# Splitting the first gate and up step of a fused layer norm, attention and feed-forward kernel into halves

## What was changed

The order in which the first rows and weights are loaded, the order of statistics and normalization of tiles 1 and 2, and the order of the first casts are altered. ScalarE runs one small copy on an unused place before its first real work, so that the table load comes there. Step (0,0) is computed as two parts of two row tiles each (256 columns, the same weight blocks loaded once per part), and the transposes of tiles 2 and 3 stand between the parts. Gate of part 1 ends before the event that ScalarE waits for, and up of part 1 before that of VectorE, as before the step's whole.

```diff
--- before.py
+++ after.py
@@ -65,7 +65,7 @@
 def norm_order():
 
 
-    order = [("st", 0), ("st", 1), ("no", 0), ("st", 2), ("no", 1), ("st", 3), ("no", 2), ("no", 3),
+    order = [("st", 0), ("st", 1), ("no", 0), ("no", 1), ("st", 2), ("st", 3), ("no", 2), ("no", 3),
              ("st", 4), ("st", 5), ("no", 4), ("st", 6), ("no", 5)]
     x = 7
     for qb in range(4):
@@ -437,9 +437,11 @@
                     s.dma_start(out=out_h[t * 128:(t + 1) * 128, hf * 512:(hf + 1) * 512],
                                 in_=sum_of(t)[:, hf * 512:(hf + 1) * 512]).then_inc(s_ol, 16)
 
-            for x in range(4):
-                load_rows(x)
+            load_rows(0)
+            load_rows(1)
             load_first_gate_up(0)
+            load_rows(2)
+            load_rows(3)
             load_first_gate_up(1)
             for x in range(4, 8):
                 load_rows(x)
@@ -788,11 +790,12 @@
                 a.activation(out=wgu[:, hb, half, :, :].rearrange("p c h -> p (c h)"),
                              in_=wgi[hb][:, half, :], func=AF.Copy).then_inc(s_wc, 1)
 
+            a.wait_ge(s_half, 1)
+            a.activation(out=rs[:, 0:8], in_=half[:], func=AF.Copy)
+
             for w in ORDER:
                 if w[0] == "x":
                     x = w[1]
-                    if x == 3:
-                        cast(0, 0)
                     a.wait_ge(s_tt, x + 1)
                     if x < 16:
                         dst = xnq[:, x, :, :]
@@ -808,8 +811,10 @@
                     a.activation(out=dst.rearrange("p c q -> p (c q)"),
                                  in_=tr[:, (x % 2) * 1024:(x % 2 + 1) * 1024],
                                  func=AF.Copy).then_inc(s_te, 1)
+                    if x == 1:
+                        cast(0, 0)
+                        cast(0, 1)
                     if x == 3:
-                        cast(0, 1)
                         cast(1, 0)
                         cast(1, 1)
                     if x == 7:
@@ -931,6 +936,25 @@
                                    start=(c == 0), stop=(c == DC - 1))
                 ins.then_inc(s_su, 1)
 
+            def first_step():
+
+
+                lo = set_at(0)
+                for part in range(2):
+                    if part == 1:
+                        transpose_tile(2)
+                        transpose_tile(3)
+                    t.wait_ge(s_te, 2 * part + 2)
+                    for half_of, done in ((0, s_sg), (1, s_su)):
+                        t.wait_ge(s_wc, half_of + 1)
+                        to = lo + half_of * 512 + part * 256
+                        for c in range(DC):
+                            ins = t.matmul(ps[:, to:to + 256], wgu[:, 0, half_of, c, :],
+                                           xnq[:, 2 * part:2 * part + 2, c, :],
+                                           start=(c == 0), stop=(c == DC - 1))
+                        if part == 1:
+                            ins.then_inc(done, 1)
+
             def product(k, n):
                 lo = set_at(n)
                 t.wait_ge(s_wqk, 32)
@@ -974,7 +998,10 @@
 
             for w in ORDER:
                 if w[0] == "x":
-                    transpose_tile(w[1])
+                    if w[1] not in (2, 3):
+                        transpose_tile(w[1])
+                elif w == ("f", 0, 0):
+                    first_step()
                 elif w[0] == "f":
                     gate_up(w[1], w[2], STEP[w])
                 elif w[0] == "w":
```

## The computation

```python
xn = layernorm(x)                       # x: (2, 8192, 1024) f32
q, k, v = xn @ Wq, xn @ Wk, xn @ Wv     # (1024, 1024) each
s = softmax(causal(q @ k.T) / sqrt(1024)) @ v
h = silu(xn @ w_gate.T / 127) * (xn @ w_up.T / 127)   # int32 weights, 1024 -> 3072
g = silu(h @ w_down.T / 127)                          # 3072 -> 1024
out = x + s * g
```

## Baseline

| what | value |
|---|---|
| time, median of 3 | 1229.55 us (1229.12 to 1229.86) |
| profiled execution | 1232.77 us |
| its span, slowest core (core 2) | 1231.2 us |
| spans of the 8 cores | 1220.1 to 1231.2 us |
| granted TensorE clock of the cores | 0.990 to 0.995 of full |
| TensorE matmul busy | 1179.3 us, 96% of the span |
| VectorE, ScalarE, GpSimd busy | 479.7, 341.3, 93.0 us |
| chain of waits that ended last | 94% TensorE |

### Its profile

One profiled execution on the slowest core, in us unless ns is written; L12 is line 12 of the kernel. 1 busy time (PEld: TensorE's weight loads), 2 busy tenths in 40 slices (PEclk: granted clock), 3 DMA queues, 4 the chain that ended last, 5 costly groups with the idle time before them and its releaser, 6 DMA issues.

```text
span 1231.2 us, 18828 instructions; the slowest of 8 cores (1220.1 to 1231.2 us)
## 1 busy us (share of the span) xinstructions
PE 1179.3 (96%) x6232; PEld 570.0 (46%) x6304; DVE 479.7 (39%) x730; ACT 341.3 (28%) x498; POOL 93.0 (8%) x166
## 2 busy tenths in 40 slices
PE   4899499999999999999999999999999999999997
PEld 2444244444444444444444444444444444444443
DVE  5553144344442122321212334443444444444445
ACT  3422122222222211111113332333233233332331
POOL 2221011111120000110000000000000000000000
PEclk9899799999999999999999999999999999999999
DMA  8679998546643481744424455132024034254531
GB/s 283 220 208 183 187 253 193 151 121 183 202 103 77 86 163 52 256 121 128 129 95 112 87 162 148 50 77 78 26 78 120 26 87 129 78 145 150 159 120 69
DMA packets 63597, 163.01 MB, mean 132 GB/s; under 512 B 7184, under 2 KB 7184, under 8 KB 61712
## 3 DMA queue, kind: packets, MB, share of 16 engines
q1 hardware_dynamic: 58752, 138.73, 38.0%
q0 software_dynamic: 4752, 23.07, 11.4%
HBM read 134.51 MB, written 50.33 MB: 150 GB/s over the span
## 4 chain that ended last, share of the span: by engine, by line
PE 94%; another core or an unknown queue 2%; ACT 1%; issue 1%; DVE 1%; DMA 0%; DVEq 0%; SPq 0%; ACTq 0%
PE ps L1045 19%; PE ps L1018 19%; PE ps L922 13%; PE ps L969 13%; PE ps L929 13%; PE ps L955 5%; PE ps L1069 4%; PE pst L1029 2%; PE ps L940 2%; PE pst L904 2%; ACT xnq L808 1%; PE pst L1057 1%; DMA xst<-xq 0%; DVE bn L631 0%
## 5 line engine op out<-in xcount | busy, mean ns | idle before, releaser
L1018 PE MATMUL ps<-kbuf,qt 128*128 128x512 bf16 x1088 | 246.4, 379 | 0.0
L1045 PE MATMUL ps<-xbuf,pT 128*128 128x512 bf16 x1036 | 238.6, 379 | 4.0 <-DVE oacc L738 1.3
L922 PE MATMUL ps<-xnq,wgu_b 128*128 128x512 bf16 x768 | 186.5, 387 | 19.6 <-DVE hact L673 15.7
L929 PE MATMUL ps<-xnq,wgu_b 128*128 128x512 bf16 x768 | 184.0, 383 | 0.0
L969 PE MATMUL ps<-wd_b,hact 128*128 128x512 bf16 x752 | 164.9, 379 | 2.2 <-DVE hact L673 1.4
L1018 PEld LDWEIGHTS ps<-kbuf,qt 128*128 128x128 bf16 x1088 | 106.0, 98 | 126.4
L871 ACT ACTIVATE pT<-pst 128x1024 bf16<-128x1024 bf16 (+1 forms) x72 | 70.3, 977 | 326.3 <-PE pst L1029 326.3
L1045 PEld LDWEIGHTS ps<-xbuf,pT 128*128 128x128 bf16 x1088 | 103.4, 98 | 112.8 <-issue 1.4
L673 DVE TENSOR_TENSOR hact<-silu,ps 128x512 bf16<-128x512 bf16 x96 | 65.8, 687 | 206.6 <-PE ps L929 205.5
L696 DVE TENSOR_REDUCE mx<-ps 128x1 f32<-128x1024 f32 (+1 forms) x72 | 83.9, 1166 | 110.8 <-PE ps L1018 109.2
L922 PEld LDWEIGHTS ps<-xnq,wgu_b 128*128 128x128 bf16 x768 | 74.9, 99 | 107.5 <-issue 25.1
(11 more groups left out here) (50 smaller groups left out, 628.1 us busy)
## 6 DMA issues: line engine op xcount, KB each, us to landing
xst<-xo SPq DMA_DIRECT2D x48, 512.0 KB, 5.2
kbuf<-kT_s SPq DMA_DIRECT2D x64, 256.0 KB, 4.4
xbuf<-xn_s SPq DMA_DIRECT2D x64, 256.0 KB, 4.2
xn_s<-xnr SPq DMA_DIRECT2D x48, 256.0 KB, 5.4
kT_s<-kst SPq DMA_DIRECT2D x48, 256.0 KB, 5.6
wgu_b<-wgu POOLq DMA_DIRECT2D x20, 512.0 KB, 8.9
xst<-xq SPq DMA_DIRECT2D x16, 512.0 KB, 15.1
xres<-xq SPq DMA_DIRECT2D x16, 512.0 KB, 5.3
```

What stands on the lines that cost most here:

```text
L922: ins = t.matmul(ps[:, lo:lo + 512], wgu[:, hb % WG, 0, c, :], xnq[:, 4 * qb:4 * qb + 4, c, :], start=(c == 0), stop=(c == DC - 1))
L929: ins = t.matmul(ps[:, lo + 512:lo + 1024], wgu[:, hb % WG, 1, c, :], xnq[:, 4 * qb:4 * qb + 4, c, :], start=(c == 0), stop=(c == DC - 1))
L1018: ins = t.matmul(sc[:, 512 * i:512 * (i + 1)], qt[grp][:, tile % 4, c, :], kbuf[slot][:, :, c, :], start=(c == 0), stop=(c == DC - 1))
L1045: ins = t.matmul(ps[:, 2048 + hf * 512:2048 + (hf + 1) * 512], pT[:, n % 2, 4 * i + jj, :], xbuf[slot][:, jj, hf * 512:(hf + 1) * 512], st ...
```

## Forecast, written ahead of the run

TensorE was taken to bound the kernel, but loads the first 40 us. A front gain of 0.6 to 1 us, nearly all lost waiting, left net 0 to 0.3 us of 1229.55: forecast 1229.3 us, range 1227.2 to 1231.0.

## Timing with the edit

The kernel needs nearly the same time, 0.18% more.

| | before | after |
|---|---|---|
| time, median of 18 runs each | 1229.14 us | 1231.72 us |
| profiled execution, its span (slowest core) | 1232.77, 1231.2 us | 1231.81, 1230.2 us |
| ratio of after to before | | 1.0018, 95% interval 1.0010 to 1.0027 |

Runs in which one die ran at a lower clock are left out of the ratio. The change makes the kernel slower by about 2.2 us.

A forecast was written before the change was run, and what follows sets the result against it.

The forecast's parts named there:

- TensorE's early gain would be lost in the wait for step (3,0): First 40 us: 0.6 to 1 us gained in front, nearly all given to the wait before step (3,0).
- nine tiles: Load queue: tile 8 lands behind nine tiles and four weight loads, the same bytes in both orders.
- the start at 39.50 stays: Start of step (3,0), hung on tile 8's load: unchanged at 39.50 us, to within about 0.3 us on some cores.
- net 0 to 0.3 us of gain: Whole kernel: what remains of the front's gain after the wait, 0 to 0.3 us of 1229.55.
- The half-clock spell: TensorE at 40 to 50 us, clock 0.73: longer idle before could add 3.5 us at half clock, costing 1.7 us.
- A change within 0.2%: Whole kernel: time within 0.2% of before, chance 0.74; faster by more 0.17, slower 0.09.

## Looking back

### Why the prediction was wrong

**That TensorE's early gain would be lost in the wait for step (3,0)**, its fourth step, was right. The first product starts 3 to 4 us earlier with the change, but weights 2 and tile 8 land when they did, because the same bytes stand ahead of them in the queue (eight row tiles and four weight loads; the prediction counts nine tiles, and nothing hangs on it). Step (3,0) starts at 38.82 us on the mean of the eight cores in both traces. Putting the old load order back into the changed kernel moved neither that start (38.6 us) nor the time (1.0018 of before, as the change itself).

**The step that failed: "the start at 39.50 stays", and so the end stays, net 0 to 0.3 us of gain.** The sum stopped at 40 us. It took the 1190 us behind that as fixed, and they aren't. Near 136 us TensorE stands still for 5 to 16 us, for a 256 KB store that took 63 us to land on the slowest core while casting loads filled the DMA engines, and comes back at half clock. The page before had it in the line of the gate matmuls (19.6 us idle, 15.7 of it for VectorE's product) and in the slice from 123 to 154 us, where PE is at 4 tenths and its clock at 7. Neither was read. This wait is unequal between cores, and the slowest core is one with a long wait.

**The main cause of the outcome lies at this wait: the loss is there with it and gone without it.** The loss arises with more than one early change: seven added matmuls near 15 to 20 us in the unchanged kernel, with every step, load and cast as before, cost 0.28%, and the split of the first step into halves alone 0.20%. And with the wait taken away, by issuing one 4 MB load at 49 us in place of 90, the unchanged kernel, the changed one and the one with the seven matmuls take 0.9896, 0.9894 and 0.9898 of the time before. In numbers of the cores: the mean span of a core is 0.9 to 1.5 us longer with the change (1224.3 us, against 1222.8 to 1223.4), the slowest core of a run 2.2 us; the rest is spread. The standard deviation of a core's span is 3.3 us with the change, 2.5 without it, and 1.0 to 1.2 once the wait is gone.

**The half-clock spell**, named as the strongest way to slower (1231.3 us), came near in the time, and that was in part luck: the spell in 40 to 50 us does not give the loss by itself. It stays when the wait at 136 us is taken away, and then the changed kernel is as fast as the unchanged one. But it may well be one link. Taking it away from both kernels by 14 matmuls in TensorE's idle time made them alike (1.0004 and 1.0008 of before, mean spans 1221.8 and 1221.9 us), although the wait at 136 us was still there. So the loss goes when either is gone. The half-clock time over the whole span, 2 x (1 - clock) x span, grew with the change from 15.8 us (50 runs) to 17.4 (14 runs) on the mean of the cores, worth 0.8 us at most, since part of it lies in waits.

**What stays open** is how some microseconds of earlier activity reach a wait 100 us later. That the wait itself grows is not shown: its mean over the cores is 10.3 us before, 10.9 with the change, 12.0 with the halves alone and 10.3 with the seven early matmuls, one trace of each, and cores of one trace differ by more than that. Nor does the lateness of TensorE explain it. Within a run lateness goes with more than itself: over 64 cores (eight kernels that have the wait), a core that ended step (2,3), the fifteenth, near 89 us, 1 us later than the mean of its eight had a span 3.3 us longer, with a correlation of 0.49 for the part beyond the lateness itself. But between kernels it is otherwise: the mean time at which step (2,3) ends is 88.89 us before and 89.04 with the change, and 88.36 with the old load order in the changed kernel, whose mean span was 1.1 us longer than before all the same. The range (1227.2 to 1231.0) missed the median of 1231.72 because it took the stretch behind 50 us as fixed and left out the scatter of the slowest of eight unequal cores. A change within 0.2% had been given a chance of 0.74, and that held, narrowly, with 1.0018.

### What to carry to other kernels

A gain that a wait swallows need not be neutral. Before writing "the rest stays", look through the whole span for the next large single wait and ask whether it is the same on all cores; where it isn't, the slowest core is set there, and a small shift ahead of it can change which core that is and by how much. Here that wait was worth 12 us and the change 2: a large load moved out of the stretch in which the DMA engines are full into one where their share was 0.4 did more than any order of the first steps. And where one experiment makes a loss vanish, try the other suspect too: here two different ones each did.

### What the runs showed of the hardware

- More work for TensorE in its idle time is not free and not always a gain: about 3 us of added matmuls ahead of step (3,0), which kept the clock at 2.4 GHz there, left the time of the unchanged kernel where it was (1.0008), and about 3 us of them at the start cost 0.28%.
- A 256 KB store in a full DMA stretch landed 63.4 us after its issue (48.3 us on core 3, whose wait was short), with one hardware queue and casting loads on the software queue at the same time; these stores have a median of 5.4 us over the whole kernel. In the same stretch the issue of one load held SyncE for 20.42 us, and all stores behind it with it. The Trainium skill, "DMA: Bandwidth & Descriptors", section "Queues, rings and completion order", says that each engine takes turns between its queues packet by packet. No run here shows the turns themselves, but with 4 MB of the software queue moved out of the stretch the same store took 33.0 us, and the wait was gone.
- Eight cores with the same program and the same bytes waited 4.7 to 16.2 us at the same place in one execution of the changed kernel.
